# Layer norm of the update pass on ScalarE instead of VectorE

**Trace summary.** One profiled execution on the slowest core, in us unless ns is written; L12 is line 12 of the kernel. 1 busy time (PEld: TensorE's weight loads), 2 busy tenths in 40 slices (PEclk: granted clock), 3 DMA queues, 4 the chain that ended last, 5 costly groups with the idle time before them and its releaser, 6 DMA issues. The chain is left out here.

```text
span 1065.0 us, 23125 instructions
## 1 busy us (share of the span) xinstructions
PE 812.2 (76%) x6866; PEld 468.5 (44%) x6866; DVE 804.0 (75%) x1748; ACT 596.3 (56%) x1255; POOL 399.6 (38%) x688
## 2 busy tenths in 40 slices
PE   1886999999806688889884555579999998666774
PEld 1652333333305576777674333223333333344543
DVE  6667999999665256555544899879999996698982
ACT  1774777777614365666542588657777775122221
POOL 3873344433413566666652122322111210013132
PEclk9797999999955899999997666659999999799886
DMA  7394222222102334333343145532222220000001
GB/s 234 100 295 156 79 78 73 85 71 76 32 6 72 97 120 130 114 124 121 117 121 99 52 157 167 171 101 69 73 74 65 72 65 2 0 10 11 20 10 30
DMA packets 111532, 94.52 MB, mean 89 GB/s; under 512 B 10671, under 2 KB 98506, under 8 KB 111328
## 3 DMA queue, kind: packets, MB, share of 16 engines
q1 hardware_dynamic: 105920, 83.31, 25.3%
q0 software_dynamic: 4608, 8.93, 2.8%
q10 hardware_dynamic: 928, 1.32, 0.4%
HBM read 59.18 MB, written 34.08 MB: 88 GB/s over the span
## 5 line engine op out<-in xcount | busy, mean ns | idle before, releaser
L1201 ACT ACTIVATE pr<-score 128x512 f32<-128x512 f32 x512 | 279.3, 600 | 109.4 <-PE score L1269 109.4
L549 DVE TENSOR_REDUCE neg_max<-bank 128x2 f32<-128x512 f32 x480 | 303.6, 684 | 4.8 <-PE bank L533 3.4
L1269 PE MATMUL score<-qs,ks 51*128 51x256 bf16 x1024 | 178.9, 277 | 11.5 <-DVEq L1176 6.3
L533 PE MATMUL bank<-ks,qs 48*128 48x256 bf16 x960 | 168.2, 278 | 0.0
L1287 PE MATMUL p_o<-pr,vs 128*18 128x256 f32 x2048 | 163.7, 390 | 0.6 <-ACT pr L1201 0.6
L1269 PEld LDWEIGHTS score<-qs,ks 51*128 51x128 bf16 x1024 | 64.6, 95 | 153.6 <-issue 53.5
L558 POOL TENSOR_TENSOR max_parts<-neg_max,one 128x16 bf16<-128x16 f32 x64 | 14.2, 222 | 265.6 <-DVE neg_max L549 256.4
L1464 POOL DMA_INDIRECT y_scratch<-y_all,to_i x72 | 76.3, 1059 | 66.2 <-DVE y_all L1565 54.5
L1648 ACT ACTIVATE hid<-p_ha,b_slot 128x128 f32<-128x128 f32 x144 | 44.8, 363 | 98.3 <-PE p_hd L1754 79.8
L1458 POOL DMA_INDIRECT y_all<-hn_scratch,token_i x72 | 75.6, 1050 | 55.6 <-DVEq L1546 33.9
L1565 DVE COPY y_all<-p_y 128x128 f32<-128x128 f32 x72 | 20.9, 290 | 93.3 <-PE p_y L1765 58.1
(11 more groups left out here) (314 smaller groups left out, 1601.9 us busy)
## 6 DMA issues: line engine op xcount, KB each, us to landing
w_now<-w_dram SPq DMA_DIRECT2D x72, 256.0 KB
ks<-k_scratch SPq DMA_DIRECT2D x128, 96.0 KB, 2.2
qs<-q_scratch SPq DMA_DIRECT2D x128, 96.0 KB, 2.3
k_scratch<-parts SPq DMA_DIRECT2D x16, 384.0 KB, 2.8
q_scratch<-parts SPq DMA_DIRECT2D x16, 384.0 KB, 3.0
k_scratch<-parts SPq DMA_DIRECT2D x16, 256.0 KB, 2.7
q_scratch<-parts SPq DMA_DIRECT2D x16, 256.0 KB, 3.0
both<-y_scratch SPq DMA_DIRECT2D x8, 512.0 KB, 4.0
```

The lines of the kernel that those rows point to most:

```text
L533: return pe.matmul(bk[:, qt * L:(qt + 1) * L], S.qs[u][rows, place(h), qt * P:(qt + 1) * P], S.ks[u][rows, place(h), :], start=True, stop= ...
L549: return dve.tensor_reduce(S.neg_max[:, h // (H // 2), :, col:col + 1], bk[:].rearrange("p (q t) -> p q t", t=L), AX.X, ALU.max, negate=True)
L1201: act.activation(pr[s % N_PR][:, 2 * k:2 * k + 2, :], score[k][:], ACT.Exp, scale=SCALE).then_inc(exp_done, 1)
L1269: scored = pe.matmul(score[k][:, j, :], ks[u][rows, place(h), kt * P:(kt + 1) * P], qs[u][rows, place(h), :], start=True, stop=True)
```

**Old kernel.**

- time, median of 3: 1071.23 us (1070.29 to 1072.96)
- the profiled execution: own time, span: 1066.83 us, 1065.0 us
- busy, whole span: PE 812.2, DVE 804.0, ACT 596.3, POOL 399.6 us
- 605 to 618 us (fourth turn): DVE 11.38, ACT 12.29, PE 6.84, POOL 3.04 us of 13.00
- 631 to 644 us (a steady turn): DVE 11.88, ACT 10.26, PE 8.05, POOL 3.64 us of 13.00
- 670 to 683 us (last normalising turn): DVE 10.82, ACT 9.27, PE 8.49, POOL 5.33 us of 13.00
- `normalise` on VectorE: 8 times four 128x128 instructions, first at 588.2, last at 674.0 us

**Computes.**

```python
def reference(...):
    x = L0_attn_x                                  # (16, 256, 128)
    xn = _layernorm(x, axis=-1)
    s = _L0_attn_ref(xn, ...)                      # convolution, gated recurrence, W_out, RMS norm
    g = _silu(_L0_ffn_ref(xn, ...))                # attention, then 2 of 8 experts per token
    x = x + s * g                                  # <- the update pass begins here
    xn = _layernorm(x, axis=-1)                    # <- the normalising that is moved
    s = _L1_attn_ref(xn, ...)
    g = _silu(_L1_ffn_ref(xn, ...))
    return x + s * g

def _L1_attn_ref(x, qkv_w, q_norm_w, ...):
    qkv = x @ qkv_w.T                              # <- made in the update pass
    q, k, v = ...                                  # 16 heads of 8
    q = _layernorm(q, q_norm_w, q_norm_b)          # <- head norms, in the update pass
    k = _layernorm(k, k_norm_w, k_norm_b)
    k = k - k.mean(-2, keepdims=True)
    attn = softmax(q * SCALE @ k.T)
    return (attn @ v) @ proj_w.T + proj_b
```

**Modification.**

`normalise` moves from VectorE, where it stood behind `sums(a)`, to ScalarE, where it is the first work of a turn. One `tensor_scalar` (times `rstd`, plus `shift`) per tile becomes one `activation` with Identity, with the same two columns as `scale` and `bias`. The semaphores stay the same.

```diff
--- before.py
+++ after.py
@@ -1959,14 +1959,6 @@
                                                     parts[u][:, 1, 0, cols], ALU.add, ALU.subtract)
                 last.then_inc(rest_ready, 1)
 
-            def normalise(g):
-                dve.wait_ge(rstd_ready, g + 1)
-                for n in range(NT):
-                    t = g * NT + n
-                    last = dve.tensor_scalar(S.y_all[:, t, :], S.x_all[:, t, :], rstd[:, n:n + 1], shift[:, n:n + 1],
-                                             ALU.mult, ALU.add)
-                last.then_inc(normed, 1)
-
             def gate(g):
                 dve.wait_ge(z_ready, g + 1)
                 dve.tensor_tensor(zs[:], z[:], S.s_all[:, now(g), :], ALU.mult).then_inc(scaled, 1)
@@ -2002,8 +1994,6 @@
             def turn(a, b, c, d):
                 if a is not None:
                     sums(a)
-                if b is not None:
-                    normalise(b)
                 if d == NG - 2:
                     first_maxima(dve, S, 1, first_banks, FIRST_A)
                 if d is not None:
@@ -2041,6 +2031,14 @@
                     last = act.activation(parts[u][:, 1, 0, cols], nrm_t[:, 1, cols], ACT.Identity, bias=k_shift[:, s:s + 1])
                 last.then_inc(part1_ready, 1)
 
+            def normalise(g):
+                act.wait_ge(rstd_ready, g + 1)
+                for n in range(NT):
+                    t = g * NT + n
+                    last = act.activation(S.y_all[:, t, :], S.x_all[:, t, :], ACT.Identity, bias=shift[:, n:n + 1],
+                                          scale=rstd[:, n:n + 1])
+                last.then_inc(normed, 1)
+
             def silu(g):
                 act.wait_ge(acc_ready, g + 1)
                 if g:
@@ -2091,6 +2089,8 @@
                                ).then_inc(nrm_t_ready, 1)
 
             def turn(a, b, c, d):
+                if b is not None:
+                    normalise(b)
                 if d is not None:
                     head_affine(d)
                     first_part(d)
```

**After the run.** Run time went up by 0.83%.

The changed kernel took 1077.88 us (median of 13 runs) against 1070.07 us before (13 runs): ratio 1.0083, 95% interval 1.0059 to 1.0108: slower, by less than 2%. The ratio compares the fast runs alone, so the changed kernel's one slow run of 1095.46 us is not in it, and it need not equal the ratio of the two medians. On 1070 us that is 8.9 us, between 6.3 and 11.6.

The account below looks back on a forecast made before the run. The prediction took the loop from shift to shift through ScalarE's queue as the bound. Four steady turns 3.2 us, third turn 2.0, fourth 1.4 and last normalising turn 2.0 made 8.6 us: 1080 us, range 1075 to 1084.

Parts of the forecast that it names:

- the third turn: Update pass, third turn: normalising cannot start before ScalarE's squares end, so turning x starts 2.0 us later.
- a loop: Each update-pass turn: shift, normalising, turning and copying x, SiLU, VectorE's gating and statistics, ScalarE's split, next shift; 0.8 us longer.
- The last normalising turn: End of the update pass: normalising and then the affine step end at 676.54 against 674.51, 2.0 us later.
- the fourth: Fourth turn of the update pass: ScalarE has no gap, 12.29 of 13.00 us busy, so another 1.4 us.
- The prediction's rival: Update pass: VectorE's order sets the period, ScalarE's idle time takes the work; 8 turns 1.1 us shorter, 1062 us; faster 0.05.
- the price of four ScalarE instructions: Head of ScalarE's turn: four 128x128 instructions of 363 ns take about 1.45 us; a steady turn's split starts 0.8 us later.
- the 1.1 us freed on VectorE only lengthen its wait for z: Steady turns: VectorE's 1.1 us without normalising becomes longer waiting for SiLU's output z and shortens nothing.

**Why the prediction was right in direction and size, and which steps were off.**

**The main cause.** Normalising at the head of ScalarE's in-order queue puts the wait for the shift, and the 1.55 us of the four instructions, ahead of the affine step, the split and the SiLU that feed the next shift. Shown by order alone: with the same four ScalarE instructions behind the affine step a steady turn took 13.36 us, with them ahead of it 14.32, and 13.34 in the kernel before. The update pass was then 3.8 and 4.3 us longer than before (two traces) in place of 11.4; 0.7 to 1.0 us of that gain fell in the third turn, which has no affine step, and is not the order's. The second cause is that third turn, in which normalising stood behind ScalarE's squares: it grew from 8.09 to 11.35 us, and took 8.10 us with only the first two groups left on VectorE. With both remedies together, the first two groups on VectorE and ScalarE normalising the other six behind the affine step, the kernel took 1.0016 (0.9991 to 1.0040) of the time before; the change as made took 1.0083 (1.0059 to 1.0108).

The Trainium skill (TensorE: Matmul & The Clock Gate, section "Architectural detail: the array is 16× 32×32, not 1× 128×128") says that ScalarE and VectorE take their queue strictly first in, first out. The trace agrees: in the changed kernel ScalarE idled 1.17 us for the shift with all its other work of the turn standing behind.

**Right: VectorE's busy share is not the point, a loop is.** The prediction took the turn to be a loop through the shift, ScalarE's affine step, the split and the SiLU, and said that the loop grows. It did. The last normalising turn came near its term (2.0 us forecast, 2.20 measured). So did the fourth, in which ScalarE has no gap between its copy of q and k and the split: from that copy to the split it took 5.82 us in place of 4.30, 1.52 us more where 1.4 was forecast. The whole turn grew by 1.33 us only because the copy came 0.19 us sooner after the SiLU, so that it lies so near to 1.4 is luck. The prediction's rival, by which VectorE's order sets the period and the kernel falls to 1062 us, did not happen.

**Mis-sized: the price of four ScalarE instructions.** The prediction took 1.45 us from a group of 128x128 instructions of 363 ns, 0.8 us a steady turn. Those have one column operand, a bias; normalising has two, scale and bias. Alone one took 478 ns, and from the first to the start of the affine step it was 642.16 - 640.61 = 1.55 us. With some 0.1 us more between the end of the shift and the split (0.03 until normalising starts, 0.06 in the affine step) a steady turn grew by 0.99 us, four by 3.95 us in place of 3.2.

The Trainium skill (ScalarE: Activation LUTs, section "What ACT_TABLE_LOAD costs") gives 186 ns with immediate scale and bias, plus 0.833 ns for each element of a row, plus about 93 ns for each column operand, and says that neighbours overlap by about 93 ns. By that page an estimate for this instruction is 186 + 107 + 2 x 93 = 479 ns; the trace agrees with 478.

**Mis-sized: the third turn, 2.0 us forecast, 3.26 us measured.** The prediction let x be turned as soon as the squares of the kernel before had ended and the four instructions were done. Three things were missing: the squares ended 0.73 us later against the SiLU before them, as TensorE's projection to q, k and v ahead of them took 5.49 us in place of 4.76; the instructions took 0.13 us more; and TensorE turned x in 1.12 us in place of 0.66. The first of these is chance at least in part: in two executions of the kernel with the affine step ahead of normalising that projection took 4.45 and 4.78 us, and the third turn 10.32 and 10.64 us.

**Wrong: "the 1.1 us freed on VectorE only lengthen its wait for z".** That wait rose from 0.48 to 0.93 us. The larger part became a new wait of 1.47 us for `k_shift`, whose sums ScalarE's affine step now delivers late. The prediction also had VectorE normalise while ScalarE does the affine step. In the steady turn of the kernel before that it read, the affine step ended at 634.32 us and VectorE normalised only from 634.44 us on, with `k_shift` behind it:

```profile
634.44 1.11 DVE L1966 TENSOR_SCALAR y_all<-x_all,rstd,shift 128x128 f32<-128x128 f32 x4
635.47 0.16 DVE L1923 TENSOR_SCALAR k_shift<-k_sum 128x2 f32<-128x2 f32 x1
...
639.60 0.69 DVE L1972 TENSOR_TENSOR zs<-z,s_all 128x512 f32<-128x512 f32 x1 [0.48 <-ACT z L2048]
```

The forecast sum does not use this reading. The conclusion that the freed time wins nothing here held: with VectorE's normalising put back beside ScalarE's the turn stayed at 14.33 us. But the freed time was not worthless in itself. With three quarters of VectorE's normalising left out and ScalarE untouched the turn fell from 13.34 to 12.56 us. The change took work off the path on VectorE and put it on the path on ScalarE.

**The total.** The terms forecast 8.6 us and the timed runs gave 8.9 us (6.3 to 11.6). The trace of the changed kernel shows 11.4 us in the pass: 0.26 in the second turn, 3.26 in the third, 1.33 in the fourth, 3.95 in four steady turns, 2.20 in the last and 0.43 behind its split. The prediction had no term for the first and the last of these. So that the total came nearer than its terms is in part luck: in that trace they fell short by 2.8 us, and the timed runs show less than that trace. The two agree only at the edge of the interval (11.4 of 1070 us is 1.0107). How much of the difference is the projection in the third turn, which changes from execution to execution, no run here separates.

**What to carry to other kernels.**

Moving an instruction to an engine with idle time is a matter of its place in that engine's queue: put it where its input has already landed and where the engine waited anyway, here the 1.40 us ahead of the split, and not where everything else of the turn stands behind its wait. Even so no order tried here was faster than the kernel before: the best one took 1.0016 of its time, though 0.78 us a turn came off when three quarters of the work were left out. Measure a pipeline by the time from one turn's mark to the next, and cost an instruction from one with the same operands. Fill and drain turns need a sum of their own: here the third turn alone lost 3.3 us, as much as about three steady turns.

**What the runs showed of the hardware.**

TensorE's granted clock made the third turn worse. The rows give us, busy time and count of PE, PEld, DVE, ACT and POOL, the granted clock, the DMA share and GB/s. First comes the kernel before, the turning of x (above) and the stretch ahead of it (below):

```profile
597.85:598.60 0.75, 0.66 (x4) 0.42 (x4) 0.17 (x1) 0.55 (x2) 0.00 (x0) 0.90 0.41 85
595.00:597.80 2.80, 0.90 (x3) 0.19 (x1) 2.77 (x11) 1.86 (x3) 1.24 (x3) 0.99 0.01 3
```

Then the changed kernel, in the same order:

```profile
602.45:603.65 1.20, 1.12 (x4) 0.72 (x4) 0.37 (x1) 0.01 (x1) 0.00 (x0) 0.50 0.00 0
599.00:602.40 3.40, 0.00 (x0) 0.00 (x0) 1.46 (x1) 3.40 (x7) 0.00 (x0) 1.00 0.46 154
```

The same four instructions took 0.66 us at 0.90 and 1.12 us at 0.50 of 2.4 GHz, that is at 1.2 GHz. In the kernel before the turning began at 597.89 us, after 1.99 us of idle time and the higher clock still held for most of it. In the changed kernel a clock of 1.00 was granted while TensorE did no work in the 3.40 us shown, and it was gone when the turning began at 602.49 us, after 4.07 us of idle time. The third turn came out this way in every trace: 4.07 us idle and 1.12 us in the three executions in which ScalarE normalised the second group, 1.02 to 1.99 us idle and 0.66 us in the five in which VectorE normalised it, in one of them a single tile.

The idle time just ahead does not settle it by itself. In the steady turns of both kernels the four instructions took 1.11 or 1.12 us after 1.21 to 2.60 us of idle time, with a granted clock of 0.50 where it was read, as over this line of the kernel before:

```profile
635.61 1.12 PE L2118 MATMUL p_x<-cst,y_all 128*128 128x128 f32 x4 [2.30 <-DVE y_all L1966]
```

So moving work between two engines made a third one slower here, by 0.46 us in one turn: its work came late and met the lower clock. Why the clock fell is not shown, as no run varied TensorE's idle time alone.
